# Graph kernel: nodes without incoming edges point at 1024 rows in turn instead of at one row

**Profiler page.** The page is one execution under the profiler, slowest core; times in us unless marked ns, Lnnn a source line. Parts: engine busy times, 40 slices in busy tenths (PEclk is TensorE's granted clock), DMA queues, the critical chain, the costliest instruction groups (busy, mean ns, idle before and its releaser), DMA issues. The chain is left out here.

```text
span 4013.7 us, 52983 instructions
## 1 busy us (share of the span) xinstructions
PE 3116.2 (78%) x13631; PEld 1771.3 (44%) x13631; DVE 2713.4 (68%) x7654; ACT 1823.3 (45%) x4246; POOL 2343.8 (58%) x2356
## 2 busy tenths in 40 slices
PE   0688879989987477877267888868888888888887
PEld 0455546655554133433124555534444444444443
DVE  3677868666664267786414545558888888888886
ACT  0455556655654367776113434434343433333332
POOL 1424777777775777770276766015555565656554
PEclk9898889999998579999658999989999999999998
DMA  5995454444442468876699899553444444444442
GB/s 78 339 382 206 126 182 151 144 141 137 135 141 83 107 189 246 257 239 214 46 69 155 189 177 182 166 141 104 106 110 110 114 113 113 113 116 114 116 110 66
DMA packets 515560, 604.91 MB, mean 151 GB/s; under 512 B 124115, under 2 KB 329003, under 8 KB 513320
## 3 DMA queue, kind: packets, MB, share of 16 engines
q1 hardware_dynamic: 440104, 480.85, 38.4%
q0 software_dynamic: 75264, 121.82, 18.9%
HBM read 326.79 MB, written 259.13 MB: 146 GB/s over the span
## 5 line engine op out<-in xcount | busy, mean ns | idle before, releaser
L1950 PE MATMUL rg_p_msg<-rg_of_rel,keep_wrel 128*128 128x512 f32 x1568 | 788.8, 606 | 0.3 <-DVE rg_of_rel L1786 0.2
L1745 POOL DMA_INDIRECT rg_far<-tab_delta,rg_at_edge x392 | 380.9, 972 | 510.5 <-issue 352.4
L1537 POOL DMA_INDIRECT g_x<-tab_x,keep_at x392 | 384.0, 980 | 328.1 <-POOLq L1423 165.9
L858 POOL DMA_INDIRECT fi_xd<-in_x,keep_dst_at x392 | 399.6, 1019 | 288.9 <-issue 114.6
L1786 DVE SCALAR_TENSOR_TENSOR rg_of_rel<-rg_p_kind,rg_hT 128x512 f32<-128x512 f32 x784 | 532.6, 680 | 1.8 <-ACT rg_hT L1893 1.8
L1758 POOL DMA_INDIRECT out<-rg_res,rg_ends x392 | 395.4, 1009 | 205.5 <-issue 180.3
L865 POOL DMA_INDIRECT tab_aug<-keep_numbers,keep_place x392 | 393.0, 1002 | 178.0 <-issue 119.2
L1889 ACT ACTIVATE rg_h<-rg_y,rg_shift,rg_scale 128x128 f32<-128x128 f32 x784 | 312.4, 481 | 379.3 <-DVE rg_shift L353 379.3
L1272 POOL DMA_INDIRECT g_x<-tab_aug,keep_src_at x392 | 390.6, 996 | 152.6 <-issue 114.3
L742 ACT ACTIVATE fi_h<-fi_xd,fi_shift,fi_scale 128x128 f32<-128x128 f32 x392 | 161.4, 482 | 351.2 <-DVE fi_shift L731 347.3
L742 ACT ACTIVATE fi_h<-fi_y,fi_shift,fi_scale 128x128 f32<-128x128 f32 x784 | 320.2, 480 | 0.1
(11 more groups left out here) (243 smaller groups left out, 6432.1 us busy)
## 6 DMA issues: line engine op xcount, KB each, us to landing
tab_aug<-in_x_aug SPq DMA_DIRECT2D x50, 1031.2 KB, 15.0
fi_y<-in_x SPq DMA_DIRECT2D x196, 256.0 KB, 3.0
out<-fi_res SPq DMA_DIRECT2D x196, 256.0 KB
g_wide<-g_weight SPq DMA_DIRECT2D x196, 256.0 KB
tab_xd<-fi_xd SPq DMA_DIRECT2D x98, 256.0 KB, 3.0
tab_xs<-g_x SPq DMA_DIRECT2D x98, 256.0 KB, 3.1
tab_x1f<-g_x1f SPq DMA_DIRECT2D x98, 256.0 KB
tab_x<-g_x1e SPq DMA_DIRECT2D x98, 256.0 KB
```

The source lines that it names most:

```text
L858: eng.indirect_dma_start(xd[s][:, j, :], None, inp["x"][:, :], bass.IndirectOffsetOnAxis(ap=keep["dst_at"][:, at:at + 1], axis=0)).then_in ...
L1537: eng.indirect_dma_start(x[s][:, j, :], None, tab["x1"][:, :], bass.IndirectOffsetOnAxis(ap=keep["at"][:, at:at + 1], axis=0)).then_inc(ga ...
L1745: eng.indirect_dma_start(far[u][:, j, :], None, tab["delta"][:, :], bass.IndirectOffsetOnAxis(ap=at_edge[u][:, j:j + 1], axis=0)).then_inc ...
L1950: last = eng.matmul(p_msg[u][:, :], keep["wrel"][:, r, :], of_rel[:, r, :], start=(r == 0), stop=(r == R - 1))
```

**Timings so far.**

- median of 3 runs: 3990.82 us
- profiled execution, its own time: 4015.5 us
- its span: 4013.7 us
- PE, DVE, ACT, POOL busy: 78%, 68%, 45%, 58% of the span
- granted clock of TensorE, mean: 0.914
- gathers of gat1 (line 1272): 392, mean 996 ns on GpSimd
- gathers of gat2 (line 1537): 392, mean 980 ns
- gathers of rgcn (line 1745): 392, mean 972 ns
- HBM read, written: 326.79 MB, 259.13 MB

**Task.**

```python
h = relu(layernorm(x))
x1 = gat_layer(h, src, dst, w, W1, al1, ar1)   # N x 128; zero for a node without incoming edges
x2 = gat_layer(x1, src, dst, w, W2, al2, ar2)
x = x + concat(x1, x2) @ Wm + bm
h = relu(layernorm(x))
W = einsum('rb,bio->rio', comp, basis)         # one matrix per relation
msg = einsum('ni,rio->rno', h, W)[edge_type, src]
agg = segment_sum(msg / count(edge_type, dst), dst)
out = agg + h @ root + bias
x = x + where(out >= 0, out, alpha * out)
```

**Patch.** The tables `tab_x1` and `tab_delta` get 1024 rows past the edges' own, and the host's number for node n is 50176 + n mod 1024. The stage of the edge rows fills them: zeros from a tile of 128 x 1024 elements, `bm` by one transfer that reads the input row 1024 times.

```diff
-ZERO_ROW = EP
+EMPTY = 1024
...
-        zero, no_edge = m.sb("zero", [1, F]), m.sb("no_edge", [128, J], i32)
+        zero, no_edge = m.sb("zero", [128, EMPTY // 128 * F]), m.sb("no_edge", [128, J], i32)
...
-            eng.dma_start(tab["x1"][ZERO_ROW:ZERO_ROW + 1, :], zero[:, :]).then_inc(stored, 16)
-            eng.dma_start(tab["delta"][ZERO_ROW:ZERO_ROW + 1, :], keep["bmrow"][:, :]).then_inc(stored, 16)
+            eng.dma_start(tab["x1"][EP:EP + EMPTY, :].rearrange("(p n) f -> p (n f)", p=128), zero[:, :]).then_inc(stored, 16)
+            eng.dma_start(tab["delta"][EP:EP + EMPTY, :], inp["bm"].partition_broadcast(EMPTY)).then_inc(stored, 16)
...
-            eng.memset(no_edge[:, :], ZERO_ROW).then_inc(ready, 1)
+            eng.memset(no_edge[:, :], EP).then_inc(ready, 1)
...
-              "x1": ((EP + 1, F), fp32), "delta": ((EP + 1, F), fp32),
+              "x1": ((EP + EMPTY, F), fp32), "delta": ((EP + EMPTY, F), fp32),
...
-    x_aug[:, F] = np.full(N, ZERO_ROW, np.int32).view(x.dtype)
+    x_aug[:, F] = (EP + np.arange(N) % EMPTY).astype(np.int32).view(x.dtype)
```

**Estimate beforehand.** The prediction took GpSimd's issue of 392 gathers to bound the second attention stage's gain. It summed 3990.8 - 32 (that stage) - 16 (relation stage) + 8 (stores) = 3951 us and predicted 3950 us, range 3900 to 3985.

**Effect.** The changed kernel took 3889.97 us (median of 4 runs, 3886.76 to 3898.41), the kernel before 3987.82 us (median of 4). The profiled execution of the kernel before was 28 us slower than its median, so differences between the two traces overstate the gain by about that; the sizes are taken from the experiments further down.

The account below looks back on a forecast made before the run.

Parts of the forecast that it names:

- That the shared row makes packets slow: Second attention stage's fill: one shared row makes packets take 0.59 us; 1024 rows should bring them to about 0.15 us.
- Second attention stage, 32 us forecast: Gathers of the second attention stage: 32 us less, from a 36 us excess over GpSimd's pace, TensorE being nearly full.
- the bound: Second attention stage: gain bounded by GpSimd issuing 392 gathers, 544.9 us from first to last against 508.8 in the first.
- TensorE is nearly full too: Second attention stage: TensorE has little room left, so 32 us are counted of the 36 us excess.
- the floor: First attention stage: 508.8 us from first to last gather, taken as nearly GpSimd's own pace.
- Relation stage, 16 us forecast: Relation stage: VectorE's 97.6 us wait for gathered rows shrinks by 16 us.
- a sixth: Relation stage: share of VectorE's 97.6 us wait counted as gain, as gathers compete with loads and GpSimd's issue remains.
- Stores, 8 us forecast: Before the first stage: about 1 MB of added stores costs 8 us, part overlapping stores already there; 20 us at worst.
- the slow half: Added stores: only the half reading one bias row over and over may be as slow as the shared-row gathers.
- The rate used: Added stores: at the shared-row gathers' 5.86 MB in 120 us, 1 MB would take 21 us.

**Why the prediction was right in its cause and wrong in its size.**

The main cause: 65% of the rows that two stages gather were one and the same 512-byte row of HBM, and one row asked for that often is a slow source, about 33 GB/s by an estimate (65% of 6.08 MB in 120 us, with the gathers landing late); spread over 1024 rows, the kernel took 98 us less. With the new tables stored but one row used again the kernel took 4005.17 us; with 1024 rows 3889.97. With one row in the relation stage alone it took 3945.78 us and with one row in the second attention stage alone 3947.85 us, so the two stages gain 56 and 58 us. The stores give back the rest, about 16 us; timed alone, with one row used, they cost 12 to 24. The region's size is not it: 16 rows in 8 KB took 3893.33 us, and 2 rows 3901.30 us.

- **That the shared row makes packets slow: right.** A gathered packet fell from 0.59 to 0.18 us in the fill of the second attention stage (forecast 0.15). The forecast compared two stages whose fills differ in more than the row; that the slowness returns with the one row, in the same stage and tables, is what shows the cause.
- **Second attention stage, 32 us forecast: 58 measured.** The step that failed is the bound: the prediction took the time from the first to the last gather for all that could shrink, and put what lies behind the last gather at nothing. With one row in this stage alone, the gathers took 530.0 us and the stretch from the last of them to the next stage 152.1; in the changed kernel they took 498.4 and 124.7. So 32 us came where the forecast looked, and 27 us behind it. What held TensorE back was another load: the `tab_x1f` loads shared the crowded DMA engines. TensorE's wait for them in the stretch of the gathers was 49.3 us with one row in this stage alone and 43.5 with one row in both, 60.9 in the slower profiled run of the kernel before, and 12.0 in the changed kernel. So TensorE fell behind: it started its last transpose 34 us after the last gather was issued in the kernel before, which is six blocks at 5.6 us of the eight that its buffers hold, and 7 us after it in the changed kernel. "TensorE is nearly full too" was a misreading of 82% busy at a mean granted clock of 0.91, with that wait in it; without it TensorE ran 93% busy at 0.97. That the first 32 us agree with the forecast is partly luck. The forecast took 544.9 us from a slow execution (the other two profiles with one row in this stage have 530.0 and 523.6), and as the floor the 508.8 us of the first attention stage, where this stage reached 498.4.
- **Relation stage, 16 us forecast: 56 measured.** VectorE waited 97.6 us for gathered rows in 89 blocks, and I counted a sixth, on the guess that the loads beside them and GpSimd's issue would keep the rest. That share was mis-sized: the wait fell by 42 us to 55.7, and smaller waits, for TensorE's output and ScalarE's estimate, fell by 11 more, together 53 us in 89 blocks. A block went from 13.40 to 12.80 us, and 98 blocks x 0.60 us = 59 us. There are only two buffers, and a gather is issued when the block before is added, so the landing of a block's last gather lies in the loop that each block closes. On the chain that ended last it took 5.3 us from issue to landing before and 3.9 us after (medians of 46 and 64 such stretches in about 90 blocks), 5.4 us with one row in this stage alone and 4.2 us with two rows. A block gained less than these 1.4 us, because other waits set the pace of the remaining blocks: the chain hung on the gathers in about half of them before and two thirds after. The median landing over all four gathers of a block, 3.2 us with one row and 2.6 us with the rows spread (in the variant that also reads the bias from 1024 rows), hides this. The chain alone would not have given the size: it put 20% of the relation stage on these gathers before and after.
- **Stores, 8 us forecast: 11 to 14 by the start of the first gather, 12 to 24 by the timed ratio.** I named the repeated read of the bias row as the slow half but took too little for it. The rate used, 5.86 MB in 120 us, was that of all gathered rows; the shared row's part of it, 65%, is 32 GB/s, at which 0.52 MB take 16 us by this estimate. The store ran at 33 to 35 GB/s; read from 1024 source rows, the first gather started at 88.8 us instead of 95.7 to 99.1. That variant also used larger packets, so the change probably paid at its start for the same thing that it mended later, but this is not shown apart from the packet size.
- **The sum.** 58 + 56 - 16 = 98 us, against 32 + 16 - 8 = 40 forecast; the 16 us of the stores are what the two gains leave over. The direction was right, the time lay below the range, and both gains were cut down by arguments that no row carried.

The Trainium skill, "DMA: Bandwidth & Descriptors", section "Latency and other measured facts", reports copies between HBM tensors at about half rate when the partitions' rows lie 4 or 8 MiB apart, and calls the mechanism, an aliasing of HBM channels, an inference. The runs here agree with its general sense, that the pattern of HBM addresses and not only the bytes sets the rate, in another pattern: with 65% of the gathered rows at one address a packet took 0.52 us, with two neighbouring rows 0.24, with 1024 rows 0.18. Which part of the memory serializes the reads no run here shows.

**What to carry to other kernels.**

A padding, default or broadcast row that many indirect transfers share is a hot spot even at 512 bytes: spread it over a few rows (2 gave most of the gain here, 16 all of it), and mind the transfer that fills them. A DMA share near 1 at a low GB/s is the sign to look for, but read it with the packet size: here packets of 2 KB took 0.59 us, while in the kernel before from 62 to 66 us, before the first gather, the share was 2.01 at 8 GB/s with packets of some 16 bytes. The gain then includes other loads on the same engines and the buffers that the consumer still has to work off when the last gather has been issued. In a loop with two buffers, look at the landing time of the last gather of a block and at how many blocks wait for it: here 1.4 us less for the last gather gave 0.6 us a block.

**What the runs showed of the hardware that I had not expected.**

A store that read one 512-byte row over and over ran at 33 to 35 GB/s, with the 16 DMA engines counted as busy (0.88 to 1.02). The gathers of the second attention stage, with one row used again, carried 6.08 MB in 120 us, by an estimate 65% of it from the shared row: 33 GB/s, about that same rate, and their landing rose to 13.6 us. With two rows the same load landed in 3.1 us. The relation stage asks in bursts: four gathers 1.3 us apart in a block of 13 us. By an estimate each wants 43 KB of the shared row, 65% of 128 rows, which 34 GB/s give in 1.3 us: again about the limit, within the burst. There the last gather landed after 5.3 us instead of 3.9, and that was worth 56 us, though the DMA engines were busy only 42% of this stage. With two rows VectorE still waited 64.2 us for them there, with 1024 about 56.
